# SyncE's order of bias reads, the lag of pass 2 and the width of the weighing burst in a relative-position attention kernel

### Which function is being tuned?

```python
bias_r = einsum('bhid,rd->bhir', qh, rel_pe)            # 129 distances
bias = take_along_axis(bias_r, clip(j - i, -64, 64) + 64, axis=-1)
attn = softmax(einsum('bhid,bhjd->bhij', qh, kh) + bias, axis=-1)
out = einsum('bhij,bhjd->bhid', attn, vh)
```

### Which lines change?

SyncE issues the read of a bias chunk behind the write of the next chunk, and each chunk's write has a semaphore of its own. Chunk 0 of the next pair is written ahead of the read of this pair's last chunk. LAG goes from 3 to 4. The weighing of a tile is four matmuls of 512 columns behind chunk 3 instead of four of 256 behind chunk 1 and four behind chunk 3.

```diff
--- before.py
+++ after.py
@@ -102,7 +102,7 @@
         max_b = sem("max_b")
         ring_ready = sem("ring_ready")
         ring_used = sem("ring_used")
-        skew_written = sem("skew_written")
+        skew_written = [sem(f"skew_written{c}") for c in range(NC)]
         win_loaded = [sem(f"win_loaded{c}") for c in range(NC)]
         shift_ready = sem("shift_ready")
         shift_split = sem("shift_split")
@@ -176,13 +176,13 @@
                 sp.wait_ge(ring_used, RING[("bias", s - 1, c * TC + 2)] + 1)
                 t0 = c * TC
                 sp.dma_start(skew[t0:t0 + TC, :].rearrange("t (p w) -> p t w", w=3 * P + 1)[:, :, 0:RB],
-                             bias_rows[:, t0:t0 + TC, :]).then_inc(skew_written, 16)
+                             bias_rows[:, t0:t0 + TC, :]).then_inc(skew_written[c], 16)
 
             def read_skew(s, c, first=False):
                 t0 = c * TC
                 if not first:
                     sp.wait_ge(max_b, NT * (s - 1) + t0 + TC)
-                sp.wait_ge(skew_written, 16 * (NC * s + c + 1))
+                sp.wait_ge(skew_written[c], 16 * (s + 1))
                 image = skew[t0:t0 + TC, 0:P * 3 * P].rearrange("t (p w) -> p t w", w=3 * P)
                 lo, hi = (1, TC) if c == 0 else (0, TC - 1) if c == NC - 1 else (0, TC)
                 if c == 0:
@@ -194,22 +194,21 @@
             def step(s):
                 if has_pair(s - 1):
                     store_shift(s - 1)
+                if has_pair(s + 1):
+                    write_skew(s + 1, 0)
                 if has_pair(s) and s > 0:
                     read_skew(s, NC - 1)
                 if has_pair(s + 2):
                     load_pass1(s + 2)
                 if has_pair(s + 1):
-                    write_skew(s + 1, 0)
                     load_pass2(s + 1)
-                    read_skew(s + 1, 0)
                 if has_pair(s - 2):
                     store_acc(s - 2)
                 if has_pair(s + 1):
                     load_values(s + 1)
                     for c in range(1, NC):
                         write_skew(s + 1, c)
-                        if c < NC - 1:
-                            read_skew(s + 1, c)
+                        read_skew(s + 1, c - 1)
                 if 2 <= s < 2 + B:
                     sp.dma_start(x_rows[s - 2, :, E:XR], turns).then_inc(turned, 16)
 
@@ -220,6 +219,7 @@
             sp.wait_ge(zero_done, 32)
             for c in range(NC):
                 write_skew(0, c)
+            for c in range(NC):
                 read_skew(0, c, first=True)
             for s in range(NH + 2):
                 step(s)
@@ -271,7 +271,7 @@
                 unit = RING[("bias", s, t)]
                 act.wait_ge(ring_ready, unit + 1)
                 if s >= 0:
-                    act.wait_ge(skew_written, 16 * (NC * s + t // TC + 1))
+                    act.wait_ge(skew_written[t // TC], 16 * (s + 1))
                 act.activation(bias_rows[:, t:t + 2, :], ps_ring[unit % 3][:, :].rearrange("p (t r) -> p t r", t=2),
                                ACT.Copy).then_inc(ring_used, 1)
 
@@ -436,23 +436,20 @@
                 for _ in range(FILLS):
                     pe.matmul(ps_ring[RING[("exp", s, t, 0)] % 3][:, 0:RB], ones[:, 0:P], ones, start=True, stop=True)
 
-            def weigh(s, t, half):
+            def weigh(s, t):
 
                 (s1, t1) = (s, t - 1) if t else (s - 1, NT - 1)
                 r, n = block_of(s1, t1)
-                cols = slice(half * CH // 2, (half + 1) * CH // 2)
-                if half == 0:
-                    pe.wait_ge(ring_used, RING[("exp", s1, t1, 3)] + 1)
-                if half == 0 and n == 0:
+                pe.wait_ge(ring_used, RING[("exp", s1, t1, 3)] + 1)
+                if n == 0:
                     pe.wait_ge(values_zero, SLOTS)
                     pe.wait_ge(v_loaded[r % SLOTS], 16 * (r // SLOTS + 1))
                     if r > 0:
                         pe.wait_ge(acc_kept, r)
                 for c in range(NC):
-                    last = pe.matmul(ps_acc[32 * c:32 * c + 32, cols], v_head[r % SLOTS][:, n, :], probs[:, 4 * (n % 2) + c, cols],
-                                     start=n == 0 and half == 0, stop=n == NT - 1 and half == 1)
-                if half == 1:
-                    last.then_inc(av_done, 1)
+                    last = pe.matmul(ps_acc[32 * c:32 * c + 32, :], v_head[r % SLOTS][:, n, :], probs[:, 4 * (n % 2) + c, :],
+                                     start=n == 0, stop=n == NT - 1)
+                last.then_inc(av_done, 1)
 
             def step(s):
                 if has_pair(s + 1):
@@ -473,8 +470,8 @@
                             pass2_win(s, t, u, True)
                         if u == 3 and t % 2 == 0 and has_pair(s + 1):
                             bias_pair(s, t)
-                        if u % 2 and has_weigh(s, t):
-                            weigh(s, t, u // 2)
+                        if u == 3 and has_weigh(s, t):
+                            weigh(s, t)
                     if t == 0 and has_pair(s - 1):
                         turn_shift(s)
 
@@ -486,7 +483,7 @@
                 step(s)
 
 
-LAG = 3
+LAG = 4
 SLOTS = 3
 FILLS = 32
```

### What does the profiler show before the change?

How to read it: one execution, slowest core, us unless ns; L and a number is a source line. 1 busy time by engine, 2 the same in 40 slices (tenths; PEclk the granted TensorE clock), 3 DMA queues, 4 the chain that set the end, 5 groups by cost and what they waited for, 6 DMA issues and landing times. The chain is left out here.

```text
span 4548.4 us, 84987 instructions
## 1 busy us (share of the span) xinstructions
PE 3871.5 (85%) x33339; PEld 2096.7 (46%) x33340; DVE 2964.3 (65%) x4421; ACT 2838.4 (62%) x5420; POOL 800.8 (18%) x696
## 2 busy tenths in 40 slices
PE   7533999999999999999999999999999999572783
PEld 4312544444445454444544444445444444362562
DVE  3216776777777776776777777777777776358354
ACT  4320677777777777776777777777777777210352
POOL 0000111111111111111111111111111111131574
PEclk8765899999999999998999999999999999785897
DMA  6656566555555555555555555555555552470355
GB/s 202 210 194 137 127 149 144 131 130 129 127 128 125 124 134 131 132 132 126 128 124 123 127 131 132 134 134 129 125 123 126 131 131 58 145 242 3 98 139 135
DMA packets 549948, 605.87 MB, mean 133 GB/s; under 512 B 164193, under 2 KB 496577, under 8 KB 529089
## 3 DMA queue, kind: packets, MB, share of 16 engines
q1 hardware_dynamic: 515232, 559.76, 49.9%
q0 software_dynamic: 13312, 20.98, 2.5%
q10 hardware_dynamic: 21024, 19.93, 1.3%
HBM read 358.49 MB, written 245.21 MB: 133 GB/s over the span
## 5 line engine op out<-in xcount | busy, mean ns | idle before, releaser
L268 ACT ACTIVATE a_probs<-a_ps_ring 128x512 f32<-128x512 f32 x4096 | 2276.1, 595 | 860.3 <-PE a_ps_ring L399 819.9
L335 DVE CUSTOM_DVE_ANT_1 a_s_win<-a_ps_b,a_bias_win 128x1024 f32<-128x1024 f32 x960 | 1175.8, 1225 | 589.7 <-PE a_ps_b L369 588.9
L329 DVE TENSOR_REDUCE a_maxima<-a_ps_a 128x1 f32<-128x1024 f32 x1024 | 1252.3, 1223 | 343.7 <-PE a_ps_a L369 281.1
L452 PE MATMUL a_ps_acc<-a_probs,a_v_head 128*32 128x256 f32 x16384 | 1365.1, 406 | 0.4 <-ACT a_probs L268 0.4
L399 PE MATMUL a_ps_ring<-a_q_st,a_ka 64*128 64x512 f32 (+3 forms) x2304 | 887.3, 439 | 160.2 <-issue 160.1
L244 POOL TENSOR_TENSOR a_s_win<-a_s_win,a_neg_max 128x1024 f32<-128x1024 f32 (+2 forms) x320 | 487.7, 1545 | 2949.4 <-DVE a_neg_max L344 2949.4
L399 PE MATMUL a_ps_ring<-a_q_st,a_kb 64*128 64x512 f32 (+3 forms) x2048 | 714.7, 399 | 0.0
L399 PEld LDWEIGHTS a_ps_ring<-a_q_st,a_ka 64*128 64x128 f32 x2304 | 401.7, 199 | 605.2 <-ACT a_probs L268 340.0
L369 PE MATMUL a_ps_a<-a_ka,a_q_st 64*128 64x512 f32 (+3 forms) x1664 | 623.0, 442 | 18.6 <-DVE a_maxima L329 18.4
L369 PE MATMUL a_ps_b<-a_kb,a_q_st 64*128 64x256 f32 (+3 forms) x1664 | 602.2, 377 | 0.8 <-DVE a_maxima L335 0.5
L413 PE MATMUL a_ps_ring<-a_ident,a_s_win 128*128 128x128 f32 x2048 | 524.5, 318 | 0.0
(11 more groups left out here) (208 smaller groups left out, 2916.5 us busy)
## 6 DMA issues: line engine op xcount, KB each, us to landing
between_skew<-a_bias_rows SPq DMA_DIRECT2D x256, 512.0 KB, 7.0
a_bias_win<-between_skew SPq DMA_DIRECT2D x128, 512.0 KB, 4.2
a_bias_win<-between_skew SPq DMA_DIRECT2D x128, 384.0 KB, 6.5
a_ka<-between_ka_parts SPq DMA_DIRECT2D x128, 272.0 KB
a_q_st<-between_q_parts SPq DMA_DIRECT2D x128, 256.0 KB
a_kb<-between_kb_parts SPq DMA_DIRECT2D x128, 256.0 KB
a_ka<-between_ka_parts SPq DMA_DIRECT2D x128, 136.0 KB
between_q_parts<-p_parts SPq DMA_DIRECT2D x32, 512.0 KB
```

The lines of the kernel that those rows point to most:

```text
L268: act.activation(probs[:, 4 * (n % 2) + c, :], ps_ring[unit % 3][:, :], ACT.Exp).then_inc(ring_used, 1)
L329: dve.tensor_reduce(maxima[buf][:, t, 0:1], ps_a[:, :], AX.X, ALU.max).then_inc(max_a, 1)
L335: dve.tensor_tensor_reduce(out=kept, in0=ps_b[:, :].rearrange("p (a w) -> p a w", a=2), in1=bias_win[:, 0:t + 2:t + 1, :], scale=1.0, scal ...
L452: last = pe.matmul(ps_acc[32 * c:32 * c + 32, cols], v_head[r % SLOTS][:, n, :], probs[:, 4 * (n % 2) + c, cols], start=n == 0 and half == ...
```

### How long did it take before?

| | us |
|---|---|
| median of three runs | 4587.31 |
| profiled execution | 4550.17 |
| its span | 4548.4 |
| TensorE matmuls busy | 3871.5 (85%) |
| VectorE busy | 2964.3 (65%) |
| ScalarE busy | 2838.4 (62%) |
| mean DMA rate | 133 GB/s |
| TensorE idle before line 399, put down to "issue" | 160.1, in 51 waits |
| ScalarE exponential, 4096 of 128x512 | 2276.1, mean 0.595 |
| VectorE line 329 / line 335, mean of one | 1.223 / 1.225 |

### Faster or slower?

Run time went down by 3.6%.

The changed kernel takes 4417.61 us (4416.59 to 4424.24, three runs) against 4587.31; the ratio is 0.9637, 95% interval [0.9591, 0.9683]. That is 170 us off, where 357 were forecast, and above the upper end of the range.

What follows compares the result with a forecast made beforehand. TensorE was taken to bound the attention stage. 4587 - 220 (waits) + 3 (longer lag) - 115 (burst) = 4255 us, near 4180 with less of the wait left; predicted 4230 us, range 4120 to 4400.

Steps and rivals of the forecast that it cites:

- TensorE bounds the pace within the tiles: Attention stage: TensorE busy 5.00 of 5.00 us at full clock, 3.05 us a tile, against ScalarE's 2.7 and VectorE's 2.5.
- About 275 us lie in waits for the shift and in half clock behind them: Heads of pairs: 0.27 us a tile over 1024 tiles, 160 us in 51 waits, the rest half clock after them.
- Four fifths of that, 220 us, are gained: Waits for the shift: a fifth of 275 us stays, as one more chunk read lies ahead of the shift in the queue.
- The order takes away the delay and the lag adds 3 us of room, over 5 us together: SyncE's store of the shift: most of its 2.8 us delay goes, one more tile of lag; mean wait 3.1 us.
- The burst saves 0.13 us of start-up a tile, of which 115 us are kept: Weighing on TensorE: start-up paid once instead of twice, 133 us over 1024 tiles, 115 taken; a tile of 2.93 us.
- The strongest way to the other side, a starved ScalarE and a stalled shift: Single burst starves ScalarE by 0.3 us a tile, shift stalls behind a write and a read: 4640 us; slower 0.04.

### Why the kernel got faster by half of what was forecast

The main cause of the gain is that SyncE no longer stands still for each chunk's write to land. In the old order it waited 1327.6 us for that, its round of a pair took about 54 us whatever TensorE did (53.79 us with the single burst alone, 54.01 with four tiles of lag alone), and TensorE, which needs about 48 to 49 us for 16 tiles, waited 160.1 us at the heads of pairs and ran at half clock behind those waits. With the reads one write later the landing waits fell to 270.0 us and the wait for the shift to 1.9 us. Two kernels that differ in SyncE's order alone, both with the single burst and three tiles of lag, took 4562.98 us in the old order and 4405.1 in the new. The order and the lag without the burst took 4473.23 us against 4572.01 for the kernel before taken beside it, ratio 0.9788. The Trainium skill, in "DMA: Bandwidth & Descriptors", section "Anatomy of one DMA — SWDGE (gpsimd) path", says that a semaphore wait of a DMA happens on the sequencer that issues it, ahead of dispatch. The trace agrees: the shift was ready at 2135.02 (2134.77 and a copy of 0.25 us), but SyncE stood waiting for chunk 2's write to land until 2136.88, issued a read and a write first, and came to the shift at 2137.84.

The main cause of the shortfall is the new place of chunk 0's read, behind the stores, V's load and chunk 1's write. VectorE came to wait 222.1 us in 62 waits for such reads, 24.5 of them at the start of the stage, and behind the one of 3.25 us at 2112.77 the clock fell to 0.50. From 700 to 3500 us it was 0.96 in the mean. With that one read put back ahead of the stores, and all else as changed, the kernel took 4239.39 us, ratio 0.9275 against 0.9637, and the clock from 700 to 3500 us was 1.00.

Step by step:

- *TensorE bounds the pace within the tiles.* Right at full clock. But over a pair SyncE bounded it before the change, and the forecast did not see that.
- *About 275 us lie in waits for the shift and in half clock behind them.* Near in size: the mean pair lay 5.08 us above the shortest one before the change, and 0.6 us above it (48.62 and 48.0) with the late read put back, about 280 us in 63 pairs. The clock from 700 to 3500 us was 1.00 there against 0.94.
- *Four fifths of that, 220 us, are gained.* This is the step that failed. The wait for the shift did go, from 160.1 us to 1.9 (26.4 with the late read put back), but only about 97 us were gained by the order and the lag, since the read of chunk 0 became a new wait of 3 to 4 us a pair, worth about 166 us. The forecast looked at what lies ahead of the shift in SyncE's queue and not at when each moved read is needed. The trace of before had what was needed: chunk 1's write took 10.7 us to issue, and the read of chunk 0 was moved behind it. It did not show that the stores would come to take 15.64 us instead of 4.51.
- *The order takes away the delay and the lag adds 3 us of room, over 5 us together.* The order's part was right. The lag's was wrong as a sum: alone, four tiles gave a ratio of 1.0002, with 171.6 us of waits still there, because a delay that comes back as a period isn't shortened by room. In the new order with the late read it gave nothing either (0.9652 with three tiles, 0.9637 with four). It was worth 85 us only once the read was early (0.9462 with three tiles, 0.9275 with four).
- *The burst saves 0.13 us of start-up a tile, of which 115 us are kept.* The start-up was right, 0.99 us for one against 1.12 for two, though the durations named for it (0.22 to 0.39 us for 128 to 512 columns) give 0.45 us of passes and so 0.11. The term was sized too large: a tile that waits for nothing became 0.04 us shorter (3.04 to 3.00), some 40 us over 1024 tiles. By ratios the burst brought about 69 us, give or take 27, on top of the new order and the lag, and 13 us in the old order (0.9972), where TensorE only waited longer for the shift, 242.5 us instead of 160.1. A reading of the timeline for the rest: ScalarE sits idle 0.63 us at each burst, and the tile has become a loop through it. After a burst (0.99 us) the first exponential begins 0.59 us later; two exponentials (1.06 us, half of 2.12 for four) free the bank that the bias matmuls need; they begin 0.14 us later and take 0.43 us. That is 3.21 us, the tile of 2101.92 to 2105.13. No run tried a fourth bank for the ring.
- *The strongest way to the other side, a starved ScalarE and a stalled shift.* ScalarE is starved in part, as above, but neither came to a loss.

That the kernel with the late read put back, 4239.39 us, lies so near the sum of the forecast, 4255, is in part luck: it gained more of the waiting than the 220 us, and less by the burst than the 115.

"TensorE: Matmul & The Clock Gate" of the Trainium skill, section "HAM oscillation — how this bites in real kernels", describes a kernel whose waits for a DMA drop TensorE to the lower clock time and again. This trace agrees: 0.50 after the wait at the head of a pair, and 1.00 from 700 to 3500 us once the read-back bias (the window) came in time and 17.7 us of waits for the shift were left there.

What stays open is why two issues of SyncE last so long: 10.25 us for a chunk's write behind V's load, and 15.64 us for four small stores behind twelve loads. V's load moves 136 KB in rows of 68 bytes and takes 14.4 us to land (median), so the write's issue ends about when that load has landed; that SyncE waits there for room in its queue is argued from this, and no run took the load away. The size of the write is not the reason: chunk 2's write, as large, took 0.61 us to issue.

### What carries over to other kernels?

When an engine that issues DMAs in program order also waits for them, add up its round before you reckon with slack: if the round is as long as the period, room elsewhere and faster compute buy next to nothing. When transfers are reordered, write down for each one when its consumer needs it and how long the issues ahead of it take, not only whether the one that hurt comes sooner. Measure the parts of a change in the new order as well as alone: here the burst was worth 0.3% or 1.5%, and the lag 0 or 1.9%, by what else was waiting.

### What did the runs show of the hardware?

Issuing a DMA from SyncE took 0.3 to 0.6 us in most rows, but 10.25 us for a 512 KB write right behind a load of 136 KB in 68-byte rows, and 15.64 us for four stores of 34 KB right behind twelve loads. Where SyncE had first waited for a write behind those loads to land, the same four stores took 4.51 us. A wait of 2.49 us of TensorE was followed by about 15 us at half clock, one of 1.36 us by one stretch of 5 us at half clock. Over 2800 us of the kernel with the late read put back, 20 such waits of 17.7 us together left a mean clock of 1.00; behind two of them, of 3.14 and 2.07 us, it was 0.50 for a stretch of 5 us, and behind one of 1.70 us it stayed at 1.00.
